# First sum over the states of a state space stage moved ahead of a context wait, with pairs of value projections and their copies reordered

## The edit

On TensorE, pair 10 moves from ahead of the first sum to behind it, pair 12 from ahead of the second sum to behind it, and pair 14 from ahead of the third sum to behind it. A wait for `h_out` ahead of the last sum goes out; pair 15 already waits for the same value. On ScalarE, the copy of pair 12 moves from ahead of the exponentials of block 3 to behind them. No matmul, copy, load or store is added or dropped.

```diff
@@ TensorE, mamba() @@
                 for b in range(NB):
-                    for i in (range(3, 11), (11, 12), (13, 14), (15,))[b]:
-                        if i < PAIRS_HOISTED:
-                            hoisted(i)
-                    if b == NB - 1:
-                        pe.wait_ge(sem("h_out"), min(PAIRS_HOISTED, 14))
-                        if PAIRS_HOISTED < 16:
-                            keep_clock(14, 6)
+                    for i in (range(3, 10), (10, 11), (12, 13), (14, 15))[b]:
+                        hoisted(i)
                     pe.wait_ge(sem("weighted"), b + 1)
                     for n in range(NS):
@@ ScalarE, mamba() @@
                     ins.then_inc(*signal("dA_ready"))
-                    for i in ((6, 7), (8, 9), (10, 11, 12), (13, 14, 15))[b]:
-                        if i < PAIRS_HOISTED:
-                            hoisted(i)
+                    for i in ((6, 7), (8, 9), (10, 11), (12, 13, 14, 15))[b]:
+                        hoisted(i)
```

## The computation

```python
deltaA = jnp.exp(delta[..., None] * A)                 # 512 channels x 16 states
deltaB_u = delta[..., None] * Bm[:, :, None, :] * xi[..., None]
def step(state, inputs):
    dA_t, dBu_t, C_t = inputs
    state = dA_t * state + dBu_t
    y_t = jnp.einsum('bdn,bn->bd', state, C_t)         # the sum over the 16 states
    return (state, y_t)
_, ys = jax.lax.scan(step, state0, (deltaA..., deltaB_u..., Cm...))
y = ys.transpose(1, 0, 2) + xi * D
y = y * _silu(res)
out = y @ out_proj_w + x
...
# second cross-attention, later; v depends on the context and weights alone
kv = (cond @ kv_w + kv_b).reshape(B, condN, 2, H, hd)
```

## The kernel as it stood

| What | Value |
|---|---|
| Time, median of 3 | 1163.41 us (1160.03 to 1165.98) |
| Profiled execution, its own time | 1165.22 us |
| Its span in the profile | 1163.4 us |
| Mean granted TensorE clock | 0.982 |
| TensorE matmul busy | 1096.0 us (94%) |
| VectorE busy | 716.7 us (62%) |
| ScalarE busy | 713.8 us (61%) |
| DMA queue q1, share of 16 engines | 50.3% |

### One profiled run, no edit

One profiled execution on the slowest core, in us unless ns is written; L12 is line 12 of the kernel. 1 busy time (PEld: TensorE's weight loads), 2 busy tenths in 40 slices (PEclk: granted clock), 3 DMA queues, 4 the chain that ended last, 5 costly groups with the idle time before them and its releaser, 6 DMA issues.

```text
span 1163.4 us, 30342 instructions
## 1 busy us (share of the span) xinstructions
PE 1096.0 (94%) x12903; PEld 719.8 (62%) x12903; DVE 716.7 (62%) x1356; ACT 713.8 (61%) x1387; POOL 211.2 (18%) x128
## 2 busy tenths in 40 slices
PE   7899999999999999787979999999999999999787
PEld 4456666666666665565869745656656666666675
DVE  3676666656666667179632368777777766665432
ACT  4376677776666676737421246777777776667431
POOL 1331222121221220000000132222222231210000
PEclk9999999999999998897999999999999999999999
DMA  9754443433444343079497196556655564350730
GB/s 212 170 141 116 128 120 94 115 109 100 128 113 121 96 119 112 2 215 336 150 348 224 32 203 160 166 162 174 173 162 162 163 173 117 94 163 2 272 118 6
DMA packets 87640, 167.86 MB, mean 144 GB/s; under 512 B 10696, under 2 KB 73040, under 8 KB 86992
## 3 DMA queue, kind: packets, MB, share of 16 engines
q1 hardware_dynamic: 86224, 165.00, 50.3%
q0 software_dynamic: 384, 0.79, 0.4%
q10 hardware_dynamic: 896, 0.12, 0.1%
HBM read 79.78 MB, written 7.95 MB: 75 GB/s over the span
## 4 chain that ended last, share of the span: by engine, by line
PE 68%; DVE 14%; ACT 9%; DMA 4%; issue 3%; SPq 1%; ACTq 0%; DVEq 0%
PE ring L654 35%; PE st L654 18%; PE ot L654 14%; DVE mpart L1449 8%; ACT work L1165 6%; DMA arena<-ctxT 2%; DVE work L1473 1%; DVE work L1469 1%; ACT work L1171 1%; DMA arena<-arena 1%; SPq L435 1%; DMA qst<-rowb 1%; DMA warena<-ctxT 1%; PE ring L660 0%; PE ring L786 0%
## 5 line engine op out<-in xcount | busy, mean ns | idle before, releaser
L1449 DVE TENSOR_REDUCE mpart<-ring 128x1 f32<-128x448 f32 x896 | 527.8, 620 | 254.0 <-PE ring L654 249.5
L1165 ACT ACTIVATE work<-st 128x512 f32<-128x512 f32 x784 | 407.3, 601 | 118.9 <-PE st L654 118.1
L654 PE MATMUL ring<-arena,qst 96*128 96x448 bf16 x896 | 284.1, 358 | 7.0 <-DVE mpart L1449 4.0
L654 PE MATMUL st<-qst,arena 97*128 97x128 bf16 x3136 | 241.2, 220 | 3.0 <-DMA qst<-rowb 3.0
L654 PEld LDWEIGHTS st<-qst,arena 97*128 97x128 bf16 x3136 | 206.7, 98 | 44.6 <-ACT work L1165 6.3
L654 PE MATMUL ot<-work,arena 128*17 128x128 f32 x6272 | 229.8, 276 | 3.7 <-issue 0.8
L654 PEld LDWEIGHTS ot<-work,arena 128*17 128x17 f32 x6272 | 144.1, 97 | 69.3 <-ACT work L1165 34.2
L604 POOL TENSOR_TENSOR arena<-arena 128x896 f32<-128x896 f32 x52 | 98.2, 1888 | 339.1 <-ACT arena L1137 337.8
L654 PEld LDWEIGHTS ring<-arena,qst 96*128 96x128 bf16 x896 | 79.9, 97 | 116.2 <-issue 74.5
L611 POOL TENSOR_TENSOR arena<-arena 128x896 bf16<-128x896 f32 x52 | 98.2, 1888 | 243.6 <-ACT arena L1141 243.1
L654 PE MATMUL ring<-warena,wkv 64*128 64x448 f32 (+1 forms) x352 | 119.8, 576 | 0.0
(11 more groups left out here) (292 smaller groups left out, 784.8 us busy)
## 6 DMA issues: line engine op xcount, KB each, us to landing
arena<-arena SPq DMA_DIRECT2D x336, 224.0 KB, 3.5
arena<-ffn_W SPq DMA_DIRECT2D x16, 1024.0 KB, 13.6
warena<-ctxT SPq DMA_DIRECT2D x60, 224.0 KB, 4.9
warena<-ctxT SPq DMA_DIRECT2D x26, 448.0 KB, 4.4
arena<-f SPq DMA_DIRECT2D x2, 4096.0 KB, 25.1
scratch_v<-arena SPq DMA_DIRECT2D x8, 952.0 KB, 7.1
arena<-scratch_v SPq DMA_DIRECT2D x8, 952.0 KB, 7.4
arena<-ctxT SPq DMA_DIRECT2D x8, 448.0 KB, 6.5
```

What stands on the lines that cost most here:

```text
L654: return nc.tensor.matmul(o, l, r, start=start, stop=stop, **kw)
L1165: nc.scalar.activation(pbuf[:, n % 2, half * 512:(half + 1) * 512], st[:, 2 * (n % 2) + half], ACT.Exp).then_inc(*signal(f"{lay}_exp_done"))
L1449: V.reduce_max(mpart[:, 2 * h + hf:2 * h + hf + 1], ring[:, BANKS[step][0], 0:HALF], AX_X).then_inc(*signal(f"{lay}_b_max"))
```

## On the chip

New time over old: 0.9952, so close to no change.

| | Before | After |
|---|---|---|
| Median, 13 runs each | 1165.06 us (1160.03 to 1170.85) | 1157.80 us (1153.79 to 1165.57) |
| Ratio of after to before | | 0.9952, 95% interval 0.9932 to 0.9971 |
| Profiled execution: its own time, span | 1165.22 us, 1163.4 us | 1165.57 us, 1163.8 us |

The kernel became faster by about 0.5%: the interval of the ratio is 3.4 to 7.9 us on 1165.06 us. The profiled execution of after is the slowest of its 13, and its span equals that of before. Its stage is much shorter all the same, so the gain has to be read between marks inside the trace.

A forecast was written before the change was run, and what follows sets the result against it. TensorE was taken as the limit in the state space stage. The filled wait (3.7 us) and the clock (2.2 us) gave 5.9 us, so 1163.4 - 5.9 = 1157.5 us, taken as 1157.8 us; range 1154.0 to 1162.0 us.

The forecast's parts named there:

- The sum fits into the wait, worth 3.7 us: State space stage, TensorE: the first sum, 3.77 us, fills the 3.71 us wait for pair 10's context; some 3.7 us go.
- TensorE sets the end of this stage: State space stage: TensorE is the limit, its work almost unbroken from 547.86 us to the last sum; VectorE waits 4.14 us.
- The clock stays up, worth 2.2 us: Pair 10 on TensorE: without the idle stretch the clock stays up, 3.41 us instead of 5.64 us, another 2.2 us.
- The other moves and the dropped wait bring nothing: Behind pair 10: later sums find inputs ready, ScalarE's block 3 exponentials start earlier; the dropped wait, already met, brings nothing.
- The feed-forward stage shifts as a whole: Behind the state space stage: last context and expert weights are asked for about 6 us earlier, so feed-forward should shift whole.
- The way to a slower kernel: Pairs 12 and 14 wait for contexts, clock falls, costing two times 5.9 us; about 1169 us. Slower by over 0.5%: chance 0.05.

## Looking back

### Why the prediction was right

The main cause of the measured gain is one move: the first sum over the states, 3.8 us of TensorE work whose input was ready before the wait began, went into the time in which TensorE had stood idle for the context of pair 10 (the value projections are 16 such pairs, and two pairs use one context). From the end of pair 9 to the end of the last sum this took 37.47 us before and 31.24 us after, and with pair 10 moved alone, the rest left as it was, it took 31.15 us and the kernel was faster by 0.5 to 1.1% (ratio 0.9922). The kernel went from 1165.06 to 1157.80 us, ratio 0.9952; 1157.8 us was forecast, in a range of 1154 to 1162 us. That the two agree to 0.1 us is luck: 5.6 us of gain were forecast from a time of 1163.4 us, and over 13 runs each it was 7.3 us from 1165.06 us, with an interval of 3.4 to 7.9 us.

- **The sum fits into the wait, worth 3.7 us: right.** The idle stretch of 3.71 us is gone, and pair 10 begins at the end of the sum (545.28 us) with no wait left. The load of the context took from 536.0 to about 545.1 us (its last part was issued at 536.9 us and landed 8.2 us later), 9.1 us in all; before, it took from 538.65 to 547.82 us, 9.2 us. So it landed 3.6 us behind pair 9, as before, and only 0.2 us ahead of the end of the sum. There was little room: in the kernel with only the other moves the context came 4.7 us behind pair 9, and the sum would not have covered that. One reason that was given is wrong: the load was said to depend on pair 9, but the buffer of pair 10's context comes free with pair 7, and the load was issued as that ended (538.65 us before), 5.5 us ahead of the end of pair 9. The conclusion holds all the same, since the change moves nothing ahead of pair 9.
- **TensorE sets the end of this stage: right.** With the load of 2 MB of expert weights moved behind the last store of the value projections, and the order of the engines as before, the idle time fell to 1.11 us, the stretch to 32.27 us and the time by the same 0.5% (ratio 0.9950). Two ways of taking away the same idle time give the same gain.
- **The clock stays up, worth 2.2 us: right in kind, a little too small.** The granted clock is 1.00 in place of 0.50 (1.2 GHz) behind the idle stretch, and pair 10 took 3.1 us instead of 5.64 us, so the term is 2.5 us. The prediction had set a group of 3.41 us against it, but that group held 18 matmuls, two of them of the pair before; the 16 of one pair take 3.0 us. With both terms the trace shows 6.2 us where 5.9 us was forecast. That the idle time brings the clock down is borne out by the traces, one of each kernel: with matmuls that nobody reads put into the wait, the order otherwise as before, the clock stayed at 1.00 and pair 10 took 3.06 us. That kernel's time, though, did not move (ratio 1.0002, 0.9976 to 1.0027), so the clock's term is measured in the stage and not in the whole time.
- **The other moves and the dropped wait bring nothing: right.** With pairs 12 and 14 and ScalarE's copy reordered and pair 10 left in place, the stretch was 37.52 us and the ratio 1.0001. The kernel with pair 10 alone still had the wait that the change drops, and was no slower than the full change (ratio 0.9922 against 0.9952, with intervals that overlap).
- **The feed-forward stage shifts as a whole: not seen in the profiled execution.** It took 81.55 us in place of 77.51 us, and the whole span came out as long as before. Groups of matmuls there ran at half clock, one of them 6.70 us in place of 3.69 us. The kernel with only the neutral moves had such a group as well (5.12 us, stage 79.94 us), and the one with the late expert load, whose stretch was 5.2 us shorter, had none (77.51 us). So the moved sum is not needed for such a fall. Whether a changed order of TensorE's work favours it stays open: the three kernels with a changed order show 79.19 to 81.55 us in this stage, the other three 77.50 or 77.51 us, in one trace each. It can't cost the full change 4 us in every execution, as the 6.23 us of the stretch would then leave 2.2 us, and the whole time fell by at least 3.4 us. The 13 runs of the full change spread over 12 us, from 1153.79 us at a mean granted clock of 0.990 to 1165.57 us at 0.977, so executions of one kernel differ in how much of them runs at the lower clock.
- **The way to a slower kernel did not come.** It was that pairs 12 and 14 would each wait for their contexts and bring the clock down again. From pair 10 to the last sum TensorE's work follows without a gap, and pairs 12 and 14 take 3.0 us each.

The Trainium skill's page "TensorE: Matmul & The Clock Gate", section "HAM oscillation — how this bites in real kernels", tells of a wait for data behind which TensorE starts its next piece of work cold. This trace agrees: 0.50 behind 3.71 us of idle time, 1.00 once it is filled. The same page, section "What's actually happening", says that the number of slow matmuls at the start of a kernel is "run-variable". This case shows something like it in the middle of one: pair 10 took 5.64 us in the trace before and 4.72 us with only the other moves made, with the same instructions of TensorE ahead of it, though behind waits of 3.71 and 4.68 us.

What stays open is how much of the stage's 6.2 us the clock's part gives in an average run. One trace of each kernel shows where the clock fell in that execution only.

### What to carry to other kernels

When an engine that works through its program in order waits for a load, look for work behind the wait in that program whose inputs are already there, and compare its length with the idle time: here 3.77 us of sum against 3.71 us of wait. Also ask what else stands in the DMA queue ahead of that load, since issuing later 2 MB of weights that were first used some 80 us later (issued at 530 us, used from 610 us on) gave the same gain. Count what a group of the chain holds (x18 is not x16) before its duration is used as the price of something, and judge such a change by the stretch between two marks in the trace together with the median of many runs, as one span alone can hide it: here it was 1163.4 us before and 1163.8 us after.

### What the runs showed of the hardware

- A longer idle time did not mean a longer slow period. Behind 3.71 us of idle time pair 10 took 5.64 us, behind 4.68 us it took 4.72 us. The records put the clock at 1.00 through all of the longer wait and at 0.64 in the matmuls behind it.
- The extra matmuls kept the clock up although 1.05 us of idle time was left behind them: it was granted at 1.00, and pair 10 took 3.06 us.
- With equal code, the feed-forward stage took 77.50 to 81.55 us in the six traces, and the longer ones have groups at the lower clock. That is 4 us, two thirds of what the change saves.
- The same pattern stands earlier in the stage, and the change leaves it there. TensorE waited 3.08 us for the context of pair 6 before and 2.90 us after. The 20 matmuls behind that wait took 6.98 and 6.44 us, at a granted clock of 0.50 at first, where 20 such matmuls took 3.85 us later in the stage. This is the line of the kernel after, and no run here tried to fill that wait:

```profile
528.04 6.44 PE L654 MATMUL ring<-wkv,arena 128*128 128x256 f32 x20 [2.90 <-DMA arena<-ctxT]
```
